# A new stage order and a bank table, feed-forward down products in two pieces, and 784 values compared in each selection round

## What was changed

It replaces the times of the plan, and so the order of the stages on every engine; it takes the bank of a stage from a table (HOMES), so that a norm tile may lie in a half of a Z pair or in an O bank, and the wait for the other half follows from the table; "fdown" becomes two stages, one for each half of the hidden values, that add into one bank; and the routing weights are laid out as 4 segments of 784 tokens on 128 partitions where they were 4 by 2 chunks of 448 with one place left empty, so a round compares 784 values on a partition instead of 896. Cut to its core:

```diff
-SEGS, SLOTS = 4, 2
-assert SEGS * SLOTS >= CHUNKS
+SEGS = 4
+SEG = PIX // SEGS
+PARTS = (slice(0, T), slice(T, SEG))
+assert SEG % TL == 0
...
 TIMETABLE = {
...
     "back": {
...
-        (4, 0): 128.28, (4, 1): 152.5, (4, 2): 179.85, (4, 3): 181.32, (4, 4): 183.97, (4, 5): 187.06, (4, 6): 190.44,
...
+        (4, 0): 159.97, (4, 1): 169.88, (4, 2): 172.14, (4, 3): 173.45, (4, 4): 174.84, (4, 5): 177.13, (4, 6): 179.38,
     },
...
     "decide": {
-        (0,): 196.98, (1,): 200.09, (2,): 203.09, (3,): 206.2, (4,): 209.31, (5,): 212.42, (6,): 214.78, (7,): 217.04,
+        (0,): 187.06, (1,): 189.98, (2,): 193.13, (3,): 195.45, (4,): 197.8, (5,): 200.15, (6,): 202.5, (7,): 204.78,
     },
...
     "down": {
-        (0, 0): 36.89, (0, 1): 39.24, (0, 2): 48.96, (0, 3): 50.36, (0, 4): 51.26, (0, 5): 56.6, (0, 6): 60.04,
-        (0, 7): 60.94, (1, 0): 61.84, (1, 1): 64.64, (1, 2): 65.54, (1, 3): 66.44, (1, 4): 67.34, (1, 5): 68.24,
-        (1, 6): 71.64, (1, 7): 72.54, (2, 0): 77.77, (2, 1): 78.67, (2, 2): 81.47, (2, 3): 82.37, (2, 4): 85.17,
-        (2, 5): 86.57, (2, 6): 87.47, (2, 7): 88.37, (3, 0): 94.13, (3, 1): 95.03, (3, 2): 95.93, (3, 3): 97.78,
-        (3, 4): 105.02, (3, 5): 106.98, (3, 6): 107.88, (3, 7): 109.73, (4, 0): 114.01, (4, 1): 118.92, (4, 2): 119.82,
-        (4, 3): 123.69, (4, 4): 124.58, (4, 5): 125.48, (4, 6): 129.76, (4, 7): 130.66, (5, 0): 131.57, (5, 1): 132.47,
-        (5, 2): 133.37, (5, 3): 134.27, (5, 4): 138.65, (5, 5): 143.46, (5, 6): 144.36, (5, 7): 145.26, (6, 0): 153.98,
-        (6, 1): 155.41, (6, 2): 157.26, (6, 3): 158.16, (6, 4): 160.01, (6, 5): 160.91, (6, 6): 161.81, (6, 7): 162.71,
+        (0, 0): 40.55, (0, 1): 41.35, (0, 2): 47.05, (0, 3): 51.07, (0, 4): 51.87, (0, 5): 53.27, (0, 6): 54.07,
+        (0, 7): 58.09, (1, 0): 58.89, (1, 1): 60.74, (1, 2): 63.45, (1, 3): 64.25, (1, 4): 69.22, (1, 5): 70.02,
+        (1, 6): 72.73, (1, 7): 73.53, (2, 0): 78.04, (2, 1): 78.84, (2, 2): 82.61, (2, 3): 83.41, (2, 4): 84.31,
+        (2, 5): 85.11, (2, 6): 86.96, (2, 7): 87.76, (3, 0): 90.47, (3, 1): 91.27, (3, 2): 96.76, (3, 3): 97.56,
+        (3, 4): 99.41, (3, 5): 100.21, (3, 6): 102.06, (3, 7): 102.86, (4, 0): 105.57, (4, 1): 107.53, (4, 2): 108.33,
+        (4, 3): 113.29, (4, 4): 114.09, (4, 5): 118.19, (4, 6): 119.0, (4, 7): 120.84, (5, 0): 121.64, (5, 1): 124.36,
+        (5, 2): 125.16, (5, 3): 127.87, (5, 4): 129.72, (5, 5): 130.52, (5, 6): 131.95, (5, 7): 132.75, (6, 0): 138.3,
+        (6, 1): 143.8, (6, 2): 144.6, (6, 3): 146.89, (6, 4): 147.69, (6, 5): 150.4, (6, 6): 151.2, (6, 7): 152.63,
     },
...
     "mask": {
-        (): 220.09,
+        (): 207.84,
     },
...
     "select": {
-        (0,): 194.55, (1,): 197.44, (2,): 200.55, (3,): 203.55, (4,): 206.66, (5,): 209.77, (6,): 212.88, (7,): 215.24,
+        (0,): 184.94, (1,): 187.52, (2,): 190.44, (3,): 193.59, (4,): 195.91, (5,): 198.26, (6,): 200.61, (7,): 202.97,
     },
...
     "tc": {
...
-        (3, 1): 100.58, (3, 2): 105.92, (3, 3): 114.91, (3, 4): 135.17, (3, 5): 150.49, (3, 6): 167.51, (4, 0): 120.72,
-        (4, 1): 141.45, (4, 2): 173.7, (4, 3): 174.76, (4, 4): 175.82, (4, 5): 181.85, (4, 6): 182.91,
...
+        (3, 1): 79.74, (3, 2): 93.89, (3, 3): 106.47, (3, 4): 140.92, (3, 5): 141.79, (3, 6): 156.07, (4, 0): 153.53,
+        (4, 1): 160.41, (4, 2): 161.28, (4, 3): 163.54, (4, 4): 167.34, (4, 5): 171.27, (4, 6): 172.58,
     },
...
     "up": {
-        (0, 0): 31.73, (0, 1): 33.21, (0, 2): 37.79, (0, 3): 40.14, (0, 4): 43.12, (0, 5): 45.58, (0, 6): 47.06,
-        (0, 7): 48.01, (1, 0): 53.22, (1, 1): 54.17, (1, 2): 55.65, (1, 3): 59.09, (1, 4): 62.74, (1, 5): 63.69,
-        (1, 6): 69.14, (1, 7): 70.09, (2, 0): 73.44, (2, 1): 74.39, (2, 2): 75.87, (2, 3): 76.82, (2, 4): 79.57,
-        (2, 5): 80.52, (2, 6): 83.27, (2, 7): 84.22, (3, 0): 89.27, (3, 1): 90.22, (3, 2): 92.23, (3, 3): 93.18,
-        (3, 4): 96.83, (3, 5): 98.68, (3, 6): 99.63, (3, 7): 101.64, (4, 0): 102.59, (4, 1): 104.07, (4, 2): 108.78,
-        (4, 3): 110.63, (4, 4): 111.58, (4, 5): 113.06, (4, 6): 117.44, (4, 7): 121.78, (5, 0): 122.73, (5, 1): 126.39,
-        (5, 2): 127.33, (5, 3): 128.81, (5, 4): 136.23, (5, 5): 139.55, (5, 6): 140.5, (5, 7): 142.51, (6, 0): 146.16,
-        (6, 1): 147.11, (6, 2): 148.59, (6, 3): 149.54, (6, 4): 151.55, (6, 5): 153.03, (6, 6): 156.31, (6, 7): 159.06,
+        (0, 0): 30.67, (0, 1): 32.59, (0, 2): 37.35, (0, 3): 38.21, (0, 4): 39.6, (0, 5): 44.78, (0, 6): 45.64,
+        (0, 7): 48.82, (1, 0): 49.68, (1, 1): 54.97, (1, 2): 55.83, (1, 3): 59.79, (1, 4): 61.64, (1, 5): 62.5,
+        (1, 6): 65.15, (1, 7): 66.01, (2, 0): 68.27, (2, 1): 70.92, (2, 2): 71.78, (2, 3): 74.43, (2, 4): 75.29,
+        (2, 5): 76.65, (2, 6): 80.8, (2, 7): 81.66, (3, 0): 86.01, (3, 1): 88.66, (3, 2): 89.52, (3, 3): 92.17,
+        (3, 4): 93.03, (3, 5): 94.95, (3, 6): 95.81, (3, 7): 98.46, (4, 0): 101.11, (4, 1): 103.76, (4, 2): 104.62,
+        (4, 3): 109.23, (4, 4): 110.09, (4, 5): 111.48, (4, 6): 112.34, (4, 7): 114.99, (5, 0): 116.39, (5, 1): 117.25,
+        (5, 2): 119.89, (5, 3): 122.55, (5, 4): 123.41, (5, 5): 126.06, (5, 6): 126.92, (5, 7): 128.77, (6, 0): 133.65,
+        (6, 1): 134.51, (6, 2): 139.2, (6, 3): 140.06, (6, 4): 142.85, (6, 5): 145.5, (6, 6): 148.59, (6, 7): 149.45,
     },
...
-Z_USERS, O_USERS = ("up", "fup"), ("down", "conv", "fdown")
-EARLY_T, EARLY_N, OUT_BANKS = ("T", "Z0", "Z1", "O0", "Z0b", "Z1b"), ("N", "O1"), ("T", "N", "Z0", "Z1")
+HOMES = {
...
+    "tc": {
+        "T": [(1, 0), (1, 6), (2, 0), (2, 3), (2, 4), (2, 5), (2, 6), (3, 0), (3, 1), (3, 2), (3, 3), (3, 4), (4, 0),
+            (4, 1), (4, 4), (4, 6)],
+        "Z0": [(1, 1), (3, 5), (3, 6), (4, 3)],
+        "Z0b": [(1, 2), (4, 2)],
+        "Z1": [(1, 3)],
+        "Z1b": [(1, 4), (4, 5)],
+        "O0": [(1, 5), (2, 1)],
+        "O1": [(2, 2)],
+    },
...
+}
+PAIR_USERS, T_USERS = ("up", "fup"), ("columns", "ties")
...
+def homes():
+
+    home = {(name, *piece): bank for name, of in HOMES.items() for bank, pieces in of.items() for piece in pieces}
+    home.update({s: "T" if s[0] in T_USERS else "N" for s in ORDER if s[0] in T_USERS + N_USERS})
+    return home
+
...
+    home = homes()
+    bank, turn, partner, uses, pairs = {}, {}, {}, Counter(), Counter()
+    for s in ORDER:
+        if s not in home:
             continue
+        b = home[s]
+        if s[0] == "fdown" and s[2]:
+            bank[s], turn[s] = b, turn["fdown", s[1], 0]
             continue
+        bank[s], turn[s] = b, uses[b]
+        if s[0] in PAIR_USERS:
+            partner[s] = (b + "b", uses[b + "b"])
+            pairs[b] = uses[b] + 1
+        elif b[-1] == "b":
+            partner[s] = (b[:2], pairs[b[:2]])
+        if s[0] != "idle":
+            uses[b] += 1
+    return bank, turn, partner
...
-        WR = sb("route_rows", [P, SLOTS, T])
-        HIT = sb("route_tried", [P, SLOTS, T])
+        WR = sb("route_rows", [P, SEG])
+        HIT = sb("route_tried", [P, SEG])
...
             def turn(*stage):
 
-                b = BANK[stage]
-                need(pe, s_free[b], TURN[stage])
-                if stage[0] == "up" and TURN[stage] == first_up[b]:
-                    pe.wait_ge(s_free[b + "b"], sum(BANK[s] == b + "b" for s in BANK))
+                need(pe, s_free[BANK[stage]], TURN[stage])
+                if stage in PARTNER:
+                    other, uses = PARTNER[stage]
+                    need(pe, s_free[other], uses)
...
-                    for k in range(h, CHUNKS, SLOTS):
+                    wanted = [slice(SEG * q + PARTS[h].start, SEG * q + PARTS[h].stop) for q in range(SEGS)]
+                    for k in sorted({at // T for w in wanted for at in (w.start, w.stop - 1)}):
                         done(pe, "back", 4, k)
                     turn(*stage)
-                    for q, k in enumerate(range(h, CHUNKS, SLOTS)):
-                        last = pe.matmul(B["N"][32 * q:32 * q + 32, 0:T], col["route"], chunk(XH4, k), start=True, stop=True)
+                    for q, w in enumerate(wanted):
+                        last = pe.matmul(B["N"][32 * q:32 * q + 32, 0:w.stop - w.start], col["route"], XH4[:, w], start=True, stop=True)
                     last.then_inc(s_full["N"], 1)
                 elif name == "columns":
 
                     h, = piece
                     done(pe, "rlog", LAST_ROUTED)
                     turn(*stage)
-                    for b in range(TILES):
-                        last = pe.transpose(B["T"][0:TL, b * P:(b + 1) * P], WR[:, h, b * TL:(b + 1) * TL], ident)
+                    for b, at in enumerate(range(PARTS[h].start, PARTS[h].stop, TL)):
+                        last = pe.transpose(B["T"][0:TL, b * P:(b + 1) * P], WR[:, at:at + TL], ident)
                     last.then_inc(s_full["T"], 1)
                 elif name == "digit_count":
...
                 elif name == "fdown":
-                    k, = piece
-                    turn(*stage)
```

(239 more changed lines are left out.)

29 lines of the change are left out of this document (12 added, 17 removed), and 119 rows, old and new, of tables (HOMES, TIMETABLE).

## The computation

```python
x = x + circuit(_ln_c(x))                    # layer 1: per-image channel scale
t = tokens(x)
t = t + L0_ffn(_ln_t(t))                     # layer 2: 8 experts of 64 -> 128 -> 64, weighted by the top-2 gate
x = x + L1_conv(_ln_c(x))                    # layer 3: four 5-tap convolutions with weights of +1 and -1
t = t + L1_ffn(_ln_t(t))                     # layer 4

def L0_ffn(xf):
    probs = softmax(xf @ gate_w + gate_b)
    cw = top-2 entries of probs, zero elsewhere
    return sum(cw[:, e:e+1] * (gelu(xf @ W1[e] + b1[e]) @ W2[e] + b2[e]) for e in range(8))

def L1_ffn(x):                               # per image, S = 3136 tokens
    weights = x @ wr + br
    sel = indices of the 1567 largest weights
    y = (gelu_tanh(x[sel] @ w1 + b1) @ w2 + b2) * weights[sel]
    return x with y added at sel
```

## The kernel as it stood

| | us |
|---|---|
| median of 3 runs | 235.96 (235.41 to 236.63) |
| the profiled execution | 235.36 |
| its span, slowest core (core 4) | 233.6 |
| spans of the 8 cores | 231.7 to 233.6 |
| TensorE (PE) matmuls busy | 210.3 (90%) |
| VectorE (DVE) busy | 146.0 (62%) |
| ScalarE (ACT) busy | 128.1 (55%) |
| GpSimd (POOL) busy | 117.0 (50%) |
| mean granted TensorE clock, core 4 | 0.976 |

### Its profile

One profiled execution on the slowest core, in us unless ns is written; L12 is line 12 of the kernel. 1 busy time (PEld: TensorE's weight loads), 2 busy tenths in 40 slices (PEclk: granted clock), 3 DMA queues, 4 the chain that ended last, 5 costly groups with the idle time before them and its releaser, 6 DMA issues.

```text
span 233.6 us, 3838 instructions; the slowest of 8 cores (231.7 to 233.6 us)
## 1 busy us (share of the span) xinstructions
PE 210.3 (90%) x1272; PEld 98.4 (42%) x1272; DVE 146.0 (62%) x352; ACT 128.1 (55%) x187; POOL 117.0 (50%) x95
## 2 busy tenths in 40 slices
PE   6976889999999788899999999999999899999780
PEld 3853633335323223343344344343447533544370
DVE  2794989864555995336567454547558514757675
ACT  2572588855626962557646535568434464754160
POOL 6550022166887176564848796748725961000042
PEclk9999999889999999999999999999999999999976
DMA  6930000365894001899923630000000000000025
GB/s 155 284 114 4 0 0 1 86 158 119 171 255 98 0 0 34 190 220 237 231 59 79 159 81 0 0 3 1 0 3 3 0 0 0 0 3 0 1 76 203
DMA packets 10548, 17.67 MB, mean 76 GB/s; under 512 B 1200, under 2 KB 10272, under 8 KB 10528
## 3 DMA queue, kind: packets, MB, share of 16 engines
q1 hardware_dynamic: 10384, 17.29, 30.3%
q10 hardware_dynamic: 144, 0.13, 0.2%
HBM read 15.61 MB, written 1.81 MB: 75 GB/s over the span
## 4 chain that ended last, share of the span: by engine, by line
PE 62%; DVE 16%; issue 5%; DMA 5%; POOL 5%; ACT 4%; SPq 0%; DVEq 0%; ACTq 0%; POOLq 0%
PE up L955 22%; PE bank_O L964 17%; PE bank_T L878 5%; PE bank_O L1034 5%; PE bank_N L886 4%; PE bank_O L981 3%; POOL rstd L702 3%; DMA weight_bcast<-cw_scratch 2%; DVE norm_tok L1132 2%; DVE var_sum L1114 2%; DVE x L1165 2%; DMA const_early<-early 2%; PE bank_N L1009 1%; POOL x L711 1%; ACT L732 1%
## 5 line engine op out<-in xcount | busy, mean ns | idle before, releaser
L711 POOL TENSOR_TENSOR x<-x,weighted 128x448 f32<-128x448 f32 x56 | 63.7, 1138 | 36.1 <-DVE weighted L1236 31.9
L822 ACT ACTIVATE gelu<-up,w_first 128x896 f32<-128x896 f32 x56 | 54.6, 1003 | 40.0 <-PE up L955 23.8
L702 POOL TENSOR_TENSOR rstd<-var_sum,minus_half 112x8 f32<-112x8 f32 x23 | 37.6, 1641 | 37.2 <-DVE var_sum L1114 37.0
L955 PE MATMUL up<-norm,w_first 64*128 64x448 f32 x224 | 54.0, 584 | 2.4 <-ACT gelu L822 1.8
L964 PE MATMUL bank_O<-gelu,w_more 128*64 128x448 f32 x224 | 50.6, 555 | 2.3 <-DVE weighted L1236 0.9
L1236 DVE SCALAR_TENSOR_TENSOR weighted<-bank_O,w_first,weight_bcast 128x448 f32<-128x448 f32 x56 | 37.7, 682 | 23.0 <-PE bank_O L964 19.6
L1114 DVE TENSOR_REDUCE var_sum<-square 112x8 f32<-112x520 f32 x28 | 19.2, 693 | 20.1 <-ACT square L746 19.8
L955 PEld LDWEIGHTS up<-norm,w_first 64*128 64x128 f32 x224 | 18.8, 188 | 26.4 <-issue 24.1
L964 PEld LDWEIGHTS bank_O<-gelu,w_more 128*64 128x64 f32 x224 | 12.8, 135 | 32.6 <-issue 32.1
L722 POOL TENSOR_TENSOR x<-x,x_in 128x448 f32<-128x448 f32 x3 | 4.0, 1344 | 33.1 <-DVE x_in L1322 33.1
L878 PE MATMUL bank_T<-const_early,x 128*112 128x128 f32 x120 | 16.8, 283 | 1.8 <-DVE x L1165 1.1
(11 more groups left out here) (168 smaller groups left out, 230.6 us busy)
## 6 DMA issues: line engine op xcount, KB each, us to landing
weight_bcast<-cw_scratch SPq DMA_DIRECT2D x54, 224.0 KB, 6.4
x_in<-x SPq DMA_DIRECT2D x7, 224.0 KB, 5.8
out<-x SPq DMA_DIRECT2D x7, 224.0 KB, 2.2
w_more<-more SPq DMA_DIRECT2D x1, 626.5 KB, 10.0
w_first<-weights SPq DMA_DIRECT2D x1, 596.0 KB, 9.0
const_late<-late SPq DMA_DIRECT2D x1, 228.5 KB, 7.4
const_early<-early ACTq DMA_DIRECT2D x1, 128.0 KB, 4.1
cw_scratch<-cw_rows SPq DMA_DIRECT2D x1, 112.0 KB, 2.2
```

The lines of the kernel that those rows point to most:

```text
L702: pool.tensor_tensor(RS[:, layer - 1, k, :], VS[:, layer - 1, k, :], HALF_NEG[0:TL, :], ALU.pow).then_inc(s_rs, 1)
L711: pool.tensor_tensor(chunk(X2, k), chunk(X2 if e else X1, k), TMP[:, slot(TMP_RING, "mulw", k, e), :], ALU.add).then_inc(s_acc, 1)
L822: act.activation(G[:, n % G_RING, :, :], Z[BANK[stage]][:, :, 0:T], func, bias=bias[:, e:e + 1]).then_inc(s_free[BANK[stage]], 1)
L955: last = pe.matmul(Z[BANK[stage]][:, i, 0:T], w[h, e, :], src[h, k * T:(k + 1) * T], start=True, stop=True)
```

## Timing with the edit

New time over old: 0.9626, so faster.

The kernel takes 227.05 us after the change (226.99 to 227.18, 4 runs) against 235.78 before (4 runs); the ratio is 0.9626, 95% interval 0.9598 to 0.9653, or 8.7 us less. Executions over 1.5% slower than the fastest of the same kernel are left out of all times and ratios here.

The account below looks back on a forecast made before the run. The prediction took TensorE to bound the kernel from the first expert product to the last selection round. Gains of 3 (down rows), 4 (gaps), 2 (norm tiles) and 1 (comparison) summed to 10 us, giving 226 us, range 221.5 to 231.5.

Parts of the forecast that it names:

- Grouping by form: Expert stretch: no gain, since the old order already had some 38 runs of up and 28 of down stages, against 35 and 31.
- Long rows of down stages: Among the experts: six in a row took 5.42 us against 4.77; seven or eight such runs give about 3 us.
- pairs at most: Among the experts: the new order was claimed to have no row of down stages longer than two.
- About 4 us of gaps: Idle TensorE and lost clock at 28 to 50 us, idle at 80 to 122: about 4 of 7 us come back.
- Two norm tiles moved behind the experts: Two layer-4 norm tiles leave the experts' stretch for one where TensorE waits for that chain anyway: about 2 us, an estimate.
- The narrower comparison: Selection rounds: the 1.16 us comparison shrinks by 112 of 896 values, 0.14 us, about 1 us over 8 rounds.

## Afterwards

### Why the prediction was right in its sum, and which of its terms were not

Forecast were 226 us, made of four gains of 3, 4, 2 and 1 us; 227.05 came, 8.7 less than before. The main cause is that TensorE, which bounds the kernel from the first expert product on, passes the 56 up and 56 down stages of the experts in 124.0 us instead of 132.0 (a core at full clock), while what comes behind them got no longer. Two terms make up most of these 8.0 us: 3.1 us of waiting of down products that stood three to six in a row for one of two banks, and 3.0 us of norm-tile products that were moved out.

- **Grouping by form brings about nothing: held.** The old order had 38 runs of up and 27 of down stages, the new one 35 and 30. With grouping undone in 16 places of the changed kernel the expert stretch grew from 124.0 to 130.35 us; a form switch is dear, some 0.18 us (5.7 us over 32), but the change did not alter their number. Up stages use 64x128 of the array and down stages 128x64. The Trainium skill says in "TensorEngine Tiling (Array Packing)", section Key Properties, that changing the tiling mode drains TensorE. The price of alternating them here, 0.18 us a switch, agrees with it.
- **Long rows of down stages cost 3 us: held.** Down stages took 50.03 us before and 46.94 after. Giving every third of such a row a third bank in the old order, and nothing else, shortened the expert stretch by 3.25 us (2.7 to 3.3 by the core compared) and the kernel to 0.9879 of its time (0.9831 to 0.9928). The new order was said to have pairs at most; it has one row of four.
- **About 4 us of gaps come back, from an earlier gate chain, free banks and the clock: this step failed in size.** The waits shown among the experts went from 4.65 to 3.53 us. The largest, for the gate weights, stayed at 1.6 us. Of the lost clock little came back: on core 4 it stood at 0.92 between 28 and 50 us before and at 0.95 between 0 and 33.14 us after. It had moved from the experts, where it cost that core 1.9 us (133.74 against 131.84 in median on the others), to the stage ahead of them, where it cost some 0.6 (33.14 against 32.57 on the cores at full clock there). But the slowest core sets the time, and it spanned 1.3 us more than the median of the eight before and still 0.9 us more after. Together that is some 1.5 us.
- **Two norm tiles moved behind the experts gain 2 us: near, but not shown exactly.** They took 3.0 us out of the experts, and the two stretches behind them, up to the last count, grew by 0.3 us together, since filler products and waits made room there, as was forecast. But these stretches changed in other ways as well. With three quarters of the two tiles' products left out, TensorE's busy time fell by 1.6 us in either kernel, the stretch by 1.54 us where the tiles stood among the experts and by 1.02 us where they stood behind them. So they are not free there either, and the gain lies between a third of the 3.0 us and 2.7.
- **The narrower comparison gains 1 us: the step failed.** Comparing 896 values again cost 0.16 us. The forecast multiplied one row of the chain by eight rounds, but that row was the only round of the eight in which the chain went through the comparison: TensorE was busy 20.58 of the 20.67 us of the rounds, with the feed-forward products that stand between two counts. The rounds did get shorter, by 1.96 us, because 2.27 us of TensorE's work left them for other places. The second down products in two pieces help to use the time that is left: in one piece again, the rounds took 20.20 us instead of 18.71, and both stretches behind the experts 54.12 instead of 52.82. Neither had a term in the sum.
- **Not foreseen: a loss at the start.** The new order puts the centring of the gate weights ahead of the last norm tile of layer 1. TensorE, in order, stood there 1.3 to 2.3 us until the weights had landed. With that product put back the first expert product started at 31.48 us instead of 32.65 (median of the cores). The end, from the last count to the last store, got 0.9 us shorter; why was not tried.

So the sum came out near partly by luck: the gaps were booked some 2.5 us too high and the comparison 0.8, and part of that was met by gains that were not in it, 0.8 us in the up stages and the rest of the experts and whatever the norm tiles brought above 2 us. The shorter end and the later start cancelled.

### What to carry to other kernels

A run of stages of one form pays only until its results run out of banks: with two banks to empty in turn, the second stage of a row cost 0.75 us here and the third 1.1 us, and the profile mostly shows no idle time for it, only a group that lasts longer than its parts. Before a term is booked for a shorter operation in every round, look at what the chain of waits holds in every round; here TensorE's own products filled seven of eight, and having the second down products in two pieces was worth 1.3 us, eight times the shorter operation. Where work moves from one stretch to the next, the one that got shorter has gained nothing by itself: add the two before a gain is put down to either. An order that is planned anew should be read for the first product that waits for a load, for everything behind it on an in-order engine waits too.

### What the runs showed of the hardware that was not expected

Switching between the two forms of product costs 0.20 us for an up and 0.15 us for a down stage, at full clock, on products of 0.75 us; 16 alternations more of each cost 5.7 us. And ahead of the last stage the granted clock went to half (1.2 of 2.4 GHz), for a short stretch, on some cores and not on others: in the execution before the change it stood at 0.92 between 28 and 50 us on core 4 and at 1.00 on core 2, with TensorE busy 19.80 and 19.78 us there. An up stage at 44.67 us took 1.67 us on core 4 instead of 1.02, and the expert stretch of that core 133.74 us instead of 131.46 to 132.05. As the slowest core sets the time, such a dip on one of eight cores is enough to lengthen the kernel.
